# Folding the key and query weights with uncentred rows, and new orders for W2, the contexts and the low parts, in a cross-attention kernel

**Trace summary.** How to read it: one execution, slowest core, us unless ns; L and a number is a source line. 1 busy time by engine, 2 the same in 40 slices (tenths; PEclk the granted TensorE clock), 3 DMA queues, 4 the chain that set the end, 5 groups by cost and what they waited for, 6 DMA issues and landing times.

```text
span 80.9 us, 1341 instructions; the slowest of 8 cores (78.7 to 80.9 us)
## 1 busy us (share of the span) xinstructions
PE 70.7 (87%) x455; PEld 60.2 (74%) x455; DVE 59.0 (73%) x158; ACT 42.3 (52%) x73; POOL 44.7 (55%) x57
## 2 busy tenths in 40 slices
PE   2755999999999999999999747999999599999920
PEld 2553555657779997999999316889999599999920
DVE  0006785962689998897498887899999998499420
ACT  3303307354999225899947999999800052430000
POOL 4013568659587079999999999999920000000000
PEclk9999999999999999999999999999999999999999
DMA  0699999999999349999983000000000000002434
GB/s 4 191 245 287 267 260 324 321 377 301 309 343 327 132 83 324 239 303 292 282 345 152 5 0 0 0 0 0 0 0 8 0 0 0 0 0 83 149 104 130
DMA packets 4191, 12.51 MB, mean 155 GB/s; under 512 B 477, under 2 KB 1527, under 8 KB 3799
## 3 DMA queue, kind: packets, MB, share of 16 engines
q1 hardware_dynamic: 4144, 12.40, 50.3%
q10 hardware_dynamic: 39, 0.01, 0.1%
HBM read 11.49 MB, written 0.92 MB: 153 GB/s over the span
## 4 chain that ended last, share of the span: by engine, by line
PE 47%; DVE 18%; ACT 17%; issue 9%; DMA 5%; DVEq 0%
PE ps L315 14%; PE ps L291 8%; PE ps L293 8%; PE ps L292 8%; DMA vec_rows<-in_vecs 5%; DVE z_stats L741 3%; DVE ps L776 3%; ACT z L550 3%; ACT xt_hi L532 3%; DVE pt_lo L655 3%; DVE p_sum L789 2%; ACT pt_hi L571 2%; ACT z_hi L555 2%; PE ps L449 2%; ACT ps L567 2%
## 5 line engine op out<-in xcount | busy, mean ns | idle before, releaser
L315 PE MATMUL ps<-wkc,wkq 128*128 128x385 f32 x32 | 13.1, 573 | 1.0 <-ACT wkc L522 1.0
L977 POOL TENSOR_TENSOR rt_lo<-raw_t,rt_hi 128x750 fp32r<-128x750 f32 x6 | 10.9, 1841 | 2.1 <-ACT rt_hi L540 2.1
L315 PEld LDWEIGHTS ps<-wkc,wkq 128*128 128x128 f32 x32 | 7.1, 228 | 6.3 <-issue 3.5
L982 POOL TENSOR_TENSOR z_lo<-z,z_hi 125x384 fp32r<-125x384 f32 x12 | 11.7, 1012 | 0.0
L449 PE MATMUL ps<-pt_hi,z_hi 125*128 125x224 f32 x36 | 10.1, 281 | 0.0
L291 PE MATMUL ps<-g_hi,rt_hi 128*125 128x224 f32 x36 | 10.0, 279 | 0.1
L450 PE MATMUL ps<-pt_lo,z_hi 125*128 125x224 f32 x36 | 9.9, 275 | 0.0
L451 PE MATMUL ps<-pt_hi,z_lo 125*128 125x224 f32 x36 | 9.9, 274 | 0.0
L292 PE MATMUL ps<-g_lo,rt_hi 128*125 128x224 f32 x36 | 9.8, 272 | 0.0
L293 PE MATMUL ps<-g_hi,rt_lo 128*125 128x224 f32 x36 | 9.8, 271 | 0.0
L988 POOL TENSOR_TENSOR wvd_lo<-wvd,wvd_hi 128x512 fp32r<-128x512 f32 (+1 forms) x8 | 8.9, 1158 | 0.0
(11 more groups left out here) (112 smaller groups left out, 187.4 us busy)
## 6 DMA issues: line engine op xcount, KB each, us to landing
z<-in_ctx SPq DMA_DIRECT2D x2, 1152.0 KB, 17.6
raw_t<-in_ctx_cols SPq DMA_DIRECT2D x6, 375.0 KB, 14.1
wkq<-in_wkq SPq DMA_DIRECT2D x4, 448.0 KB, 8.2
wvd<-in_wvd SPq DMA_DIRECT2D x4, 448.0 KB, 7.5
wd_rows<-in_wd_rows SPq DMA_DIRECT2D x1, 1024.0 KB, 13.0
x<-in_x SPq DMA_DIRECT2D x2, 448.0 KB, 9.6
x_cols<-in_x_cols SPq DMA_DIRECT2D x1, 896.0 KB, 12.1
out<-x_cols SPq DMA_DIRECT2D x8, 112.0 KB, 2.7
```

The lines of the kernel that those rows point to most:

```text
L315: last = nc.tensor.matmul(into, wkq[:, e, at:at + P], wkc[:, e, 0:KD + 1], start=start, stop=stop)
L977: nc.gpsimd.tensor_tensor(rt_lo[b][:, k, :], raw_t[b][:, k, :], rt_hi[b][:, k, :].bitcast(F32), ALU.subtract).then_inc(rt_split, 1)
L982: nc.gpsimd.tensor_tensor(z_lo[b][0:MK, j, :], z[b][0:MK, j, :], z_hi[b][0:MK, j, :].bitcast(F32), ALU.subtract).then_inc(z_split[b], 1)
```

**Starting point.**

- time, median of 3 runs: 83.23 us (83.04 to 83.67)
- the profiled execution's own time: 82.67 us
- its span on the slowest core (all 8: 78.7 to 80.9): 80.9 us
- TensorE matmul busy: 70.7 us (87%)
- VectorE busy: 59.0 us (73%)
- GpSimd busy: 44.7 us (55%)
- ScalarE busy: 42.3 us (52%)
- first fold of A starts: 7.77 us
- first tile of wkq: issued, and from issue to landing (the shortest of four): 0.73 us, 4.6 us
- matmul of L338 to L341 starts after the folds: 21.83 us
- first score matmul: 31.16 us
- last matmul ends: about 77.4 us

**Reference program.**

```python
q_n  = layer_norm(x,   g_q,  be_q)            # x:   (16, 224, 512)
kv_n = layer_norm(ctx, g_kv, be_kv)           # ctx: (16, 750, 384)
q = einsum('bnq,eq->bne', q_n,  Wq) + bq      # Wq: (512, 512)
k = einsum('bmk,ek->bme', kv_n, Wk) + bk      # Wk: (512, 384)
v = einsum('bmk,ek->bme', kv_n, Wv) + bv      # Wv: (512, 384)
scores = einsum('bne,bme->bnm', q, k)         # no scaling
attn = softmax(scores, axis=-1)
c = einsum('bnm,bme->bne', attn, v)
out = x + einsum('bne,fe->bnf', c, Wd) + bd   # Wd: (512, 512)
```

**Modification.** The vectors' rows are loaded by SyncE, ahead of the weights, and no longer by ScalarE. `spread_k_rows` takes a row straight from the loaded rows: a matmul whose stationary operand is one column of the identity, repeated, picks the row and writes it to all partitions; g_kv's row comes before the turn of the vectors, be_kv's after it. The scaled tiles of Wk go into the fold uncentred, with their row sums as one column more (386 columns, not 385); `centre_wk` is gone, and A is centred where it is taken out of PSUM, with minus its mean (`negate_a`) as bias of the high part and as scalar of the low part.

In the second half TensorE runs the three blocks of the W2 fold without a break, with the second turn of the maximum in the last of them; the second bias row is spread inside the first context block, and sums and reciprocals stand inside the second batch's contexts. The lists of ScalarE, VectorE and GpSimd are reordered: `take_bias(1)` comes after the last of z's normalisations and the first `hi_w2`, additions to the first batch's sum come before the second batch's maxima, and GpSimd takes two blocks of `lo_rt` ahead of `rstd_z(0)` and one `lo_wvd` ahead of `rstd_z(1)`. Two of the contexts' PSUM places and one of the reciprocals' are exchanged.

```diff
-C_PLACES = [[(7, 0), (7, N), (2, 0)], [(4, 0), (4, N), (5, 0)]]
+C_PLACES = [[(2, 0), (2, N), (7, 0)], [(4, 0), (4, N), (5, 0)]]
...
 SUM_PLACES = [(2, 2 * N), (6, 2 * N)]
-RINV_PLACES = [(2, N), (6, 0)]
+RINV_PLACES = [(7, N), (6, 0)]
...
-            wkg, wkc = (sb(n, [P, EC, WK], on=early) for n in ("wkg", "wkc"))
+            wkg = sb("wkg", [P, EC, WK], on=early)
+            sb("early_pad", [P, EC, WK], on=early)
...
+            sp.dma_start(vec_rows[:], vecs_in).then_inc(vec_rows_loaded, 16)
             load_wkq(0)
...
-            def spread_k_rows():
-
-                pe.wait_ge(vecs_ready, 1)
-                for name, bank in (("g_kv", G_ROW_BANK), ("be_kv", BE_ROW_BANK)):
-                    for k in range(KC):
-                        last = nc.tensor.transpose(ps[:, bank, k * P:(k + 1) * P],
-                                                   vec(name)[:, k:k + 1].to_broadcast([P, P]), ident[:])
-                    last.then_inc(k_rows_filled, 1)
+            def spread_k_rows(name, bank):
+                pe.wait_ge(vec_rows_loaded, 16)
+                at = VECTORS[name][0]
+                for k in range(KC):
+                    pick = ident[0:NV, at + k:at + k + 1].to_broadcast([NV, P])
+                    last = nc.tensor.matmul(ps[:, bank, k * P:(k + 1) * P], pick, vec_rows[:], start=True, stop=True)
+                last.then_inc(k_rows_filled, 1)
 
             def fold_a(e, qc):
-                into = ps[:, A_BANK0 + qc, 0:KD + 1]
+                into = ps[:, A_BANK0 + qc, 0:WK]
                 at = KD + qc * P
                 start, stop = e == 0, e == EC - 1
                 pe.wait_ge(wkq_loaded[e], 16)
-                pe.wait_ge(wkc_ready, e + 1)
+                pe.wait_ge(k_sum_ready, e + 1)
                 pe.wait_ge(ck_ready, e + 1)
-                last = nc.tensor.matmul(into, wkq[:, e, at:at + P], wkc[:, e, 0:KD + 1], start=start, stop=stop)
+                last = nc.tensor.matmul(into, wkq[:, e, at:at + P], wkg[:, e, :], start=start, stop=stop)
                 if stop:
...
-            def context(b, k):
+            def context(b, k, js=range(MT)):
                 cols = slice(k * P, (k + 1) * P)
                 if b == 0 and k == 0:
+                    pe.wait_ge(p_added[0], PF - 1)
+                elif b == 0 and k == KC - 1:
                     pe.wait_ge(bias_row_ready, PB)
-                elif b == 0 and k == KC - 1:
-                    pe.wait_ge(p_added[0], PF - 1)
                 elif b == 1 and k == 0:
                     pe.wait_ge(p_copied, PB)
                 elif b == 1 and k == KC - 1:
                     pe.wait_ge(p_added[1], 1)
-                for j in range(MT):
+                for j in js:
                     if k == 0:
                         pe.wait_ge(z_split[b], j + 1)
                     if k == 0 and j % 2 == 0:
@@ -449,7 +450,8 @@
                     nc.tensor.matmul(into, z_hi[b][0:MK, j, cols], pt_hi[b][:, j, :], start=j == 0, stop=False)
                     nc.tensor.matmul(into, z_hi[b][0:MK, j, cols], pt_lo[b][:, j, :], start=False, stop=False)
                     last = nc.tensor.matmul(into, z_lo[b][0:MK, j, cols], pt_hi[b][:, j, :], start=False, stop=j == MT - 1)
-                last.then_inc(c_filled, 1)
+                if js[-1] == MT - 1:
+                    last.then_inc(c_filled, 1)
...
                 nc.tensor.transpose(ps[:, 4 + i % 2, 0:P], ident[:], ident[:])
+            spread_k_rows("g_kv", G_ROW_BANK)
             turn_vecs()
-            spread_k_rows()
+            spread_k_rows("be_kv", BE_ROW_BANK)
             for e in range(EC - 1):
                 for qc in range(QC):
                     fold_a(e, qc)
@@ -494,20 +497,22 @@
                     turn_top(0)
                 if j == 4:
                     spread_bias(0)
-            for e in range(EC):
-                fold_w2(0, e)
-            turn_top(1)
-            for k in range(1, KC):
+            for k in range(KC):
                 for e in range(EC):
                     fold_w2(k, e)
-                    if k == 1 and e == 1:
-                        spread_bias(1)
-            for k in range(KC):
-                context(0, k)
+                    if k == KC - 1 and e == 2:
+                        turn_top(1)
+            context(0, 0, range(PF))
+            spread_bias(1)
+            context(0, 0, range(PF, MT))
+            context(0, 1)
+            context(0, 2)
+            context(1, 0, range(PF))
             sum_p(0)
-            context(1, 0)
+            context(1, 0, range(PF, MT))
+            context(1, 1, range(PF))
             spread_rinv(0)
-            context(1, 1)
+            context(1, 1, range(PF, MT))
             sum_p(1)
             context(1, 2)
             spread_rinv(1)
@@ -517,11 +522,6 @@
...
-            def centre_wk(e):
-                act.wait_ge(k_neg_ready, e + 1)
-                nc.scalar.activation(wkc[:, e, 0:KD], wkg[:, e, 0:KD], ACT.Identity,
-                                     bias=k_neg[:, e:e + 1]).then_inc(wkc_ready, 1)
...
             def hi_a(qc):
-                act.wait_ge(a_filled, qc + 1)
-                nc.scalar.copy(a_hi[:, qc, :], ps[:, A_BANK0 + qc, 0:KD]).then_inc(a_hi_ready, 1)
+                act.wait_ge(a_neg_ready, qc + 1)
+                nc.scalar.activation(a_hi[:, qc, :], ps[:, A_BANK0 + qc, 0:KD], ACT.Identity,
+                                     bias=a_neg[:, qc:qc + 1]).then_inc(a_hi_ready, 1)
...
-            act.dma_start(vec_rows[:], vecs_in).then_inc(vec_rows_loaded, 16)
-            for e in range(EC - 1):
-                centre_wk(e)
             for t in range(NT):
                 normalise_x(t)
-            centre_wk(EC - 1)
             hi_rt(0, 0)
             hi_a(0)
...
                 normalise_z(1, j)
             hi_z(1, 0)
             hi_z(1, 1)
-            take_bias(1)
             normalise_z(1, 4)
             normalise_z(1, 5)
-            exp_p(1, 0)
-            hi_p(1, 0)
-            copy_p(1)
             hi_z(1, 2)
-            for f in range(1, PF):
+            hi_w2(0)
+            take_bias(1)
+            for f in range(PF):
                 exp_p(1, f)
                 hi_p(1, f)
-            for k in range(KC):
-                hi_w2(k)
+                if f == 0:
+                    copy_p(1)
+            hi_w2(1)
+            hi_w2(2)
             for b in range(PB):
...
@@ -660,18 +657,18 @@
                 dve.wait_ge(wkq_loaded[e], 16)
                 nc.vector.tensor_tensor_reduce(out=wkg[:, e, 0:KD], in0=wkq[:, e, 0:KD], in1=ps[:, G_ROW_BANK, 0:KD], scale=1.0,
                                                scalar=0.0, op0=ALU.mult, op1=ALU.add,
-                                               accum_out=k_sum[:, e:e + 1]).then_inc(k_sum_ready, 1)
+                                               accum_out=wkg[:, e, KD + 1:WK]).then_inc(k_sum_ready, 1)
...
-                                               accum_out=wkc[:, e, KD:KD + 1]).then_inc(ck_ready, 1)
...
-                nc.vector.tensor_scalar(k_neg[:, e:e + 1], k_sum[:, e:e + 1], -1.0 / KD, None, ALU.mult).then_inc(k_neg_ready, 1)
+                nc.vector.tensor_scalar(k_neg[:, e:e + 1], wkg[:, e, KD + 1:WK], -1.0 / KD, None, ALU.mult).then_inc(k_neg_ready, 1)
...
+            def negate_a(qc):
+                dve.wait_ge(a_filled, qc + 1)
+                nc.vector.tensor_scalar(a_neg[:, qc:qc + 1], ps[:, A_BANK0 + qc, KD + 1:WK], -1.0 / KD, None,
+                                        ALU.mult).then_inc(a_neg_ready, 1)
+
             def lo_a(qc):
                 dve.wait_ge(a_hi_ready, qc + 1)
-                lo(a_lo[:, qc, :], ps[:, A_BANK0 + qc, 0:KD], a_hi[:, qc, :], a_split)
+                nc.vector.scalar_tensor_tensor(a_lo[:, qc, :], ps[:, A_BANK0 + qc, 0:KD], a_neg[:, qc:qc + 1],
+                                               a_hi[:, qc, :].bitcast(F32), ALU.add, ALU.subtract).then_inc(a_split, 1)
...
+            scale_wk(0)
             dve.wait_ge(vecs_turned, 1)
             nc.vector.tensor_copy(vecs[:], ps[:, VEC_BANK, 0:NV]).then_inc(vecs_ready, 1)
             dve.wait_ge(vecs_ready, 1)
-            scale_wk(0)
+            dot_ck(0)
             negate_k(0)
-            dot_ck(0)
             scale_wk(1)
+            dot_ck(1)
             negate_k(1)
-            dot_ck(1)
             x_stats_of(0)
             x_stats_of(1)
             x_variance(0)
             scale_wk(2)
+            dot_ck(2)
             negate_k(2)
-            dot_ck(2)
             x_stats_of(2)
             x_stats_of(3)
             x_variance(1)
             scale_wk(3)
+            dot_ck(3)
             negate_k(3)
-            dot_ck(3)
             dot_v()
             for t in range(NT, TILES):
                 normalise_x(t)
+            negate_a(0)
             lo_a(0)
+            negate_a(1)
             lo_xt(0)
             lo_xt(1)
             lo_a(1)
+            negate_a(2)
+            negate_a(3)
             lo_xt(2)
```

(67 more changed lines are left out.)

**Predicted.** TensorE was taken to bound the kernel from first fold to last hidden matmul, with only its idle time to win. 0.35 - 0.2 + 1.5 + 0.2 = 1.85 us off 83.23 gave 81.4 us, range 80.4 to 83.1.

**Effect.** The edit saved 3.3% of the run time.

The changed kernel takes 80.41 us (80.36 to 80.71), the kernel before beside it 83.16 us: a ratio of 0.967, 95% interval 0.962 to 0.971, so 2.75 us less, where 1.85 us were forecast.

A forecast was written before the change was run, and what follows sets the result against it.

The forecast's parts named there:

- TensorE bounds the kernel, and only its idle time can be won: First fold to last hidden matmul: TensorE is busy nearly throughout; gains only at the head and between 46 and 50 us.
- The head wins 0.35 us: the first fold moves from 7.77 to 7.4 us: Head: rows spread from loaded vectors, centring and negation off the path; first fold near 7.4 us, 0.35 us earlier.
- The 0.4 us by which the vectors would hold the tile back: Head: the vectors' transfer, ahead on the same queue, delays the first weight tile by 0.4 us, from near 5.3 us.
- The negations give back 0.2 us: Between the folds and G: four negations of about 0.15 us on VectorE cost about 0.2 us.
- The stop in the W2 block is worth 1.5 of an idle 1.9 us: Middle, 46 to 50 us: TensorE idles 1.9 us in two 2 us stretches; the change should remove about 1.5 us.
- GpSimd's earlier wvd_lo and the turn moved behind the folds remove it: W2 folds: earlier wvd_lo and the second maximum's turn, moved behind the folds, should remove about 1.5 us of idle time.
- the 2.5 us forecast: Middle, GpSimd: two lo_rt of 1.8 us fill its wait for z's statistics, so wvd_lo and z_lo come about 2.5 us earlier.
- 0.2 us in the contexts, from the wait for the reciprocals: At 62 to 66 us, before the reciprocals' rows: an idle of 0.8 us may lose 0.2 us.
- The strongest way to the slower side, ScalarE's later bias row: Second batch: bias row behind some 2.4 us of ScalarE work delays exponentials and contexts; 84.3 us; chance of slower 0.10.
- a gain of 0.15 us: Head and negations together: 0.35 us won at the first fold, 0.2 us given back before G.

**Why the prediction was wrong in its size and in two of its steps.**

The main cause of the gain is that TensorE no longer stops in the W2 block. The stage from the first W2 matmul to the first context one went from 11.46 us (13.03 us where the clock fell) to 8.93 us. With all new orders of the second half and the old head the kernel took 79.69 us where the kernel before took 82.77 us on the same chip, so that these orders alone bring the whole gain and more.

Point by point:

- *TensorE bounds the kernel, and only its idle time can be won.* Right as to the place. Scores and the hidden product are the same to 0.01 us before and after, and what changed lies in the head and in the W2 block and contexts.
- *The head wins 0.35 us: the first fold moves from 7.77 to 7.4 us.* Wrong in sign. Put on top of the second half's orders, the new head raised the time from 79.69 to 80.17 us on one chip; put alone into the kernel before it gave 85.35 against 84.66 us on another, where the executions of the two overlap. The step failed in two places. Its base of 7.77 us was core 1's, the latest of eight; in the mean of the cores the kernel before began at 7.03 us (6.54 us at best), and the changed one at 7.66 us. And it let the path begin with the first weight tile and took the spreads as free. They are two groups of 1.65 and 1.62 us, because three plain float32 matmuls leave six records where three transposes leave three, at about 0.27 us each; the be_kv row's spread ends at 6.55 us, and its dot product now stands in the path ahead of the fold. That makes a floor of 7.47 us for the first fold, so the forecast start of 7.4 us was nearly met on five cores by luck, from another limit. Where the weight tile came late it set the fold instead: on core 3 the scaling waited for it until 6.47 us, and the fold began at 7.94 us. The 0.4 us by which the vectors would hold the tile back were near in the mean (5.01 to 5.38 us here, 5.06 to 5.75 us with the old and the new head on a second chip), but the latest tile moved from 5.70 to 6.53 us.
- *The negations give back 0.2 us.* Right in kind, a little small: from G to the first score 9.33 us became 9.65 us, and stayed 9.33 us with the old head and the new second half.
- *The stop in the W2 block is worth 1.5 of an idle 1.9 us.* Mis-sized: it was worth 2.5 us on a core whose clock held. 1.9 us was read from busy columns, in which a matmul of 0.39 us or more covers part of the gap to the next one, though they follow every 0.23 us. The waits of the weight loads, 0.25 + 0.94 + 0.77 + 1.25 us, say 3.2 us, and the block's length over its matmuls' pace says 2.9 us.
- *GpSimd's earlier wvd_lo and the turn moved behind the folds remove it.* Half right. The last wvd_lo did come 2.1 us earlier against the start of the W2 block, near the 2.5 us forecast. But its waits were no gain of their own: with GpSimd's new order alone they were gone, the turn of the maximum started at 48.97 us as before (48.96 us), its wait grew from 1.25 to 2.9 us, and the time was 84.44 against 84.66 us. VectorE's maximum set the end of the stop. Nor is it enough to move the turn in TensorE's list: that made the kernel 2.0 us slower, since VectorE stood idle 2.11 us for the turn and held up the third W2 block. The term that the prediction left out is VectorE's list, in which the first batch's low parts and sums now come ahead of the second batch's maxima. With those orders in place GpSimd's counts too: taken back alone out of the changed kernel, it lengthened the block by 0.3 us, on a chip where the scores took 0.8 us longer and so left GpSimd more time. The stop went with all the new orders together; VectorE's list alone, and VectorE's with the moved turn alone, were not run.
- *The clock was no term of the sum.* It should have been one. On five of eight cores of the kernel before the granted clock went to 0.50 (1.2 GHz) behind the stop, and the block lasted 13.03 us; with the stop filled by idle transposes it held on all eight, the block took 11.46 us, and the kernel 0.8 us less. The Trainium skill, in "TensorE: Matmul & The Clock Gate", Part 1 on the clock gate, says that this clock follows how busy the engine has recently been and has these two levels. By that rule a stop costs more than its length, and the trace agrees. The list of cores showed a mean clock of 0.97 for five cores and 1.00 for the page's core: a reason to look at another core before pricing a stop. Most of the 1.57 us comes back, as those cores then wait less in the contexts (13.18 against 14.21 us): block and contexts together took 26.2 us where the clock fell and 25.7 us where it held. In the profiled execution the slowest core was one whose clock held, so there the clock explains little of the time.
- *0.2 us in the contexts, from the wait for the reciprocals.* Where the clock had held, 14.21 us became 13.66 us, 0.5 us: TensorE's one wait of 0.8 us there (`PE ps L429 <- DVE rinv L798: 0.8, 1, 0.8`) is gone. Where it had fallen, that wait was absent, and 13.18 us became 13.66 us; in the mean of the cores nothing was won.
- *The strongest way to the slower side, ScalarE's later bias row.* It did not come about: the row was taken at 54.87 us on core 3, 3.6 us later than on core 1 before, yet TensorE shows no wait for the second batch's exponentials; the first batch's contexts lie in between.

So 2.5 + 0.5 us on a core whose clock held, and 3.6 us on one where it fell, stand against a forecast of 1.5 + 0.2 us, and a loss of 0.5 to 0.8 us against a gain of 0.15 us. The errors partly cancelled, and the time came out 1.0 us under the forecast; that it was no further off is luck.

**What to carry to other kernels.**

Price a stop by the distance between the instructions around it, or by the waits of the weight loads, and not by what busy columns leave over; then look at the granted clock behind it on several cores. Where an engine's idle time names a releaser, ask what stands next in its list: the wait that is taken away may have hidden a longer one, and a point where two fixed lists wait for each other must be moved in both. To leave out a copy is no gain if what replaces it is a plain float32 matmul on the engine that the path runs through. And take the base of a head's gain from all cores: one core's first fold was at 7.77 us, the mean at 7.03 us.

**What the runs showed of the hardware that was not expected.**

- Within one execution of the kernel before, the clock fell on five cores behind the stop and held on three, with the same instructions. With the turn moved alone it fell on seven. What tells these cores apart stays open.
- Transposes in the stop held the clock at 1.00 on all eight cores. The Trainium skill, in "TensorE: Matmul & The Clock Gate", Part 4 on the transpose, says that this mode does not count as busy in the same way; these float32 transposes, between few other matmuls, were enough here: without them the clock fell to 0.50 on five of eight cores. The measurement decides for this case.
- A plain float32 matmul leaves two records, a float32 transpose one: six records for three matmuls (1.65 us) against six for six transposes (1.54 us), with the granted clock given as 1.00 over both.
